# Second layer's first norms, projections and stack moved into the landmark stage's last batch, and two orders split by halves

**Profile.** How to read it: one execution, slowest core, us unless ns; L and a number is a source line. 1 busy time by engine, 2 the same in 40 slices (tenths; PEclk the granted TensorE clock), 3 DMA queues, 4 the chain that set the end, 5 groups by cost and what they waited for, 6 DMA issues and landing times. The chain is left out here.

```text
span 1825.7 us, 41223 instructions
## 1 busy us (share of the span) xinstructions
PE 1616.6 (89%) x15350; PEld 1431.7 (78%) x15350; DVE 1223.6 (67%) x3570; ACT 1108.6 (61%) x2760; POOL 623.8 (34%) x1192
## 2 busy tenths in 40 slices
PE   6766766999999999999999999999957899998875
PEld 5555655999999999998999999999945677776664
DVE  4468874776676677677667757766645677787753
ACT  2378864767766666675766667577633555555542
POOL 1458862222222222222222223232211343443332
PEclk9778986999999999999999999999978999999997
DMA  5479885033113303312320330330003444444430
GB/s 153 132 198 256 242 248 167 25 94 94 45 53 93 88 9 94 94 33 65 94 69 28 94 95 13 85 76 3 2 32 110 139 152 130 135 132 138 139 96 18
DMA packets 100544, 180.81 MB, mean 99 GB/s; under 512 B 16110, under 2 KB 78958, under 8 KB 92494
## 3 DMA queue, kind: packets, MB, share of 16 engines
q1 hardware_dynamic: 99910, 176.60, 34.7%
q10 hardware_dynamic: 432, 1.57, 0.2%
HBM read 110.88 MB, written 78.25 MB: 104 GB/s over the span
## 5 line engine op out<-in xcount | busy, mean ns | idle before, releaser
L965 POOL TENSOR_TENSOR ya<-ey,e 128x32 f32<-128x32 f32 x768 | 283.4, 380 | 752.7 <-ACT e L1002 747.7
L1222 PE MATMUL ps<-ey 128*128 128x144 f32 x3072 | 415.0, 288 | 3.0 <-DVE ey L1096 2.7
L1222 PEld LDWEIGHTS ps<-ey 128*128 128x128 f32 x3072 | 387.4, 190 | 13.7 <-DVE ey L1096 13.1
L1002 ACT ACTIVATE e<-ps 128x288 f32<-128x288 f32 x768 | 296.9, 419 | 143.1 <-PE ps L1222 110.0
L1246 PE MATMUL ps<-gu,e 128*128 128x144 f32 x2560 | 346.5, 289 | 0.4 <-DVE gu L1084 0.4
L1246 PEld LDWEIGHTS ps<-gu,e 128*128 128x128 f32 x2560 | 322.6, 190 | 10.0 <-issue 9.3
L1015 ACT ACTIVATE ey<-ps 128x288 f32<-128x288 f32 x640 | 248.7, 411 | 99.1 <-PE ps L1246 69.2
L1084 DVE SCALAR_TENSOR_TENSOR gu<-ey,e 128x256 f32<-128x256 f32 x640 | 270.6, 423 | 0.0
L1096 DVE SCALAR_TENSOR_TENSOR ey<-ey,ya 128x32 f32<-128x32 f32 x640 | 115.3, 189 | 189.7 <-ACT ey L1015 171.7
L1081 DVE SCALAR_TENSOR_TENSOR gu<-e,ey 128x32 f32<-128x32 f32 x768 | 158.7, 211 | 80.9 <-ACT e L1002 76.7
L1419 ACT ACTIVATE pT<-ps 128x768 f32<-128x768 f32 x128 | 103.7, 811 | 159.8 <-PE ps L1622 159.7
(11 more groups left out here) (195 smaller groups left out, 2954.1 us busy)
## 6 DMA issues: line engine op xcount, KB each, us to landing
k_scratch<-expo SPq DMA_DIRECT2D x16, 1024.0 KB, 4.7
k2n<-k_scratch SPq DMA_DIRECT2D x16, 1024.0 KB, 11.5
qstk<-tok_parts SPq DMA_DIRECT2D x16, 768.0 KB, 5.6
kstk<-tok_parts SPq DMA_DIRECT2D x16, 768.0 KB, 8.3
tok_parts<-partsb SPq DMA_DIRECT2D x32, 384.0 KB, 2.6
tok_parts<-partsb SPq DMA_DIRECT2D x32, 256.0 KB, 2.9
tok_parts<-tok_parts SPq DMA_DIRECT2D x28, 256.0 KB, 7.3
tok_parts<-partsa SPq DMA_DIRECT2D x18, 384.0 KB, 3.0
```

The source lines that it names most:

```text
L965: pool.tensor_tensor(ya[:, a], ey[:, a, :, P:EW], e2[:, a, :, P:EW], ALU.add).then_inc(ya_done, 1)
L1002: act.activation(e2[:, a], prod(a)[:, :, 0:EW], ACT.Copy).then_inc(sq_act, 1)
L1222: last = pe.matmul(prod(a)[:, i, 0:EW], ey[:, a, i, 0:P], ey[:, a, i, :], start=True, stop=True)
```

**Starting point.**

| | us |
|---|---|
| median of 3 runs | 1828.44 |
| lowest, highest | 1821.32, 1829.13 |
| the profiled execution | 1827.4 (span in the trace 1825.7, mean granted clock 0.952) |
| PE, DVE, ACT, POOL busy | 1616.6, 1223.6, 1108.6, 623.8 |

**Task.**

```
h = tokens(x)                                   # embedding, and STFT features of the one-hot signal
h = h + landmark_attention(layernorm(h))        # Q, K, V; landmarks; softmax kernels 1, 2, 3
h = h + ternary_ffn(layernorm(h))               # x @ W.T, W quantized to -1, 0, 1 times a scale
h = h + causal_attention(layernorm(h))          # 16 heads, mask, softmax
h = h + fourier_ffn(layernorm(h))               # real(ifft(fft(x) @ w_complex)) + bias

landmark_attention: kernel_1 @ inv(kernel_2) @ (kernel_3 @ V), where
  V0 = K.T / max(column sums of all of kernel_2)
  six times: V = 0.25 V (13 I - KV (15 I - KV (7 I - KV))), with KV = K @ V
```

**Modification.** In the token block, the last group of embeddings comes after the quantization of the ternary weight:

```diff
-                    for n in range(4, NTILE // 4, 2):
-                        embedded(n)
-
+                    embedded(4)
...
+                    embedded(6)
```

In the second block, the first logits and their maxima are issued one pair of heads at a time, with the logits of kernel 2 between them, and the mixing of the Fourier weights is cut in halves and comes a step later:

```diff
+                    def first_maxima(b, i):
+
+                        if TAIL <= b < NB:
+                            n = (b - TAIL) * 2 + i
+                            out = bank(1, 2)
+                            dve.wait_ge(first_ps, n + 1)
+                            dve.tensor_reduce(nmaxn[:, 0, 2 * n:2 * n + 2], out[:, :, 0:L], axis=AX.X, op=ALU.max, negate=True)
+                            dve.tensor_reduce(nmaxn[:, :, 2 * n:2 * n + 2].rearrange("p c j -> p j c")[:, :, 1:3],
+                                              out[:, :, L:2 * L].rearrange("p j (c n) -> p j c n", c=2),
+                                              axis=AX.X, op=ALU.max, negate=True).then_inc(first_done, 1)
...
                             ln_scale(dve, b + 5, b + 5, ln_rstd_done, y_done)
+                        first_maxima(b, 0)
                         if has(b - 1):
...
-                        if TAIL <= b < NB:
-
-                            for n in range((b - TAIL) * 2, (b - TAIL) * 2 + 2):
-                                out = bank(1, 2)
-                                dve.wait_ge(first_ps, n + 1)
-                                dve.tensor_reduce(nmaxn[:, 0, 2 * n:2 * n + 2], out[:, :, 0:L], axis=AX.X, op=ALU.max, negate=True)
-                                dve.tensor_reduce(nmaxn[:, :, 2 * n:2 * n + 2].rearrange("p c j -> p j c")[:, :, 1:3],
-                                                  out[:, :, L:2 * L].rearrange("p j (c n) -> p j c n", c=2),
-                                                  axis=AX.X, op=ALU.max, negate=True).then_inc(first_done, 1)
+                        first_maxima(b, 1)
...
+                        if TAIL <= b < NB:
+                            first_logits((b - TAIL) * 2)
...
                             transpose_y(pe, yT_ps)
+                        mixing(b, 0)
+                        logits(b + 1, 0)
                         if TAIL <= b < NB:
-                            for n in range((b - TAIL) * 2, (b - TAIL) * 2 + 2):
-                                first_logits(n)
-                        logits(b + 1, 0)
+                            first_logits((b - TAIL) * 2 + 1)
+                        mixing(b, 1)
                         logits(b + 1, 1)
-                        if b in (TAIL - 1, TAIL):
-                            mixing_weights(b - TAIL + 1)
-                        if b == TAIL + 1:
-                            mixed_weights()
```

At the start of the landmark stage, kernel 3's logits and exponentials come before kernel 1's (ACT, then PE):

```diff
                     def first():
                         for g in range(G):
-                            exponentials3(0, g, J * (g % 2))
-                            exponentials1(0, 0, g, J * (g % 2))
-                        copy_y3T(0)
+                            act.wait_ge(t3_ps, g + 1)
+                            act.activation(four(p3, g), bank(2 * g, 2), ACT.Exp, scale=2.0).then_inc(e3_done, 1)
+                        for n, (g, base) in enumerate(FIRST1):
+                            act.wait_ge(st_ps, n + 1)
+                            act.activation(four(p1[0], g), bank(base, 2), ACT.Exp, scale=2.0).then_inc(e1_done, 1)
+                            if n == 0:
+                                copy_y3T(0)
...
                     def first():
+                        pe.wait_ge(shift_loaded, 16 * 3)
+                        pe.wait_ge(nrow_done, 1)
                         for g in range(G):
-                            transposed_logits(0, g, False, J * (g % 2))
-                        kernel3_values(0)
+                            first_transposed3(g)
+                        pe.wait_ge(e3_done, 1)
+                        values_group(0, 0)
+                        for n in range(1, G):
+                            pe.wait_ge(e3_done, n + 1)
+                            first_transposed1(*FIRST1[n - 1])
+                            last = values_group(0, n)
+                        last.then_inc(y3T_ps, 1)
+                        pe.wait_ge(e1_done, 1)
+                        first_transposed1(*FIRST1[3])
```

The second layer's parts and its second stack become views of the tiles of kernels 3 and 1; SP stores the parts and loads the stack in the landmark stage, and POOL makes the reciprocal roots:

```diff
+        p3_flat = p3[:].rearrange("p h l -> p (h l)")
+        q32b = p3_flat[:, 0:1024].rearrange("p (a c l) -> p a c l", a=2, c=2)
+        restb = p3_flat[:, 1024:2048].rearrange("p (a c l) -> p a c l", a=2, c=2)
+        vstb = p3_flat[:, 2048:2560].rearrange("p (t d) -> p t d", t=NT)
+        partsb = p3_flat[:, 2560:4096].bitcast(BF16).rearrange("p (a x c l) -> p a x c l", a=2, x=3, c=2)
+        p1_flat = p1b[:].rearrange("p h l -> p (h l)")
+        stackb = [p1_flat[:, n * 2048:(n + 1) * 2048].bitcast(BF16).rearrange("p (h l) -> p h l", l=L) for n in range(2)]
...
+                    sp.wait_ge(st_ps, NB * G)
+                    sp.wait_ge(layer["q_parts"], 1)
+                    store_groups(sp, tok_parts[1][0, 0], partsb[:, 0], Q_PARTS, layer["parts_stored"])
+                    sp.wait_ge(layer["k_parts"], 1)
+                    store_groups(sp, tok_parts[1][0, 1], partsb[:, 1], K_PARTS, layer["parts_stored"])
+                    sp.wait_ge(layer["parts_stored"], STORES)
+                    for f in range(2):
+                        heads_f = slice(f * HALF * L, (f + 1) * HALF * L)
+                        for a, stack in enumerate((qstk, kstk)):
+                            sp.dma_start(stack[0:STACK].rearrange("p h l -> p (h l)")[:, heads_f],
+                                         tok_parts[1][0, a].rearrange("x (d g) c l -> (x d) (g c l)", d=HD)[:, heads_f])\
+                              .then_inc(layer[f"stk{f}_loaded"], 16)
...
+                    def next_layer(slot):
+
+                        for at, kind, c in ((0, "tern", 0), (3, "attn", 0), (4, "tern", 1), (10, "attn", 1)):
+                            if slot == at:
+                                root(kind, c)
```

ACT's share of the moved work, by slot (0 to 11 are the twelve iterations of the last batch, with .5 after the cube's turn):

```diff
+                    def next_layer(slot):
+
+                        if slot == 2.5:
+                            layer_features(turn3["tern", 0])
+                        if slot == 5.5:
+                            layer_features(turn3["attn", 0])
+                        if slot == 6.5:
+                            copy_part(0, 0, bq[1], layer["q_ps"], layer["q_done"])
+                        if slot == 7:
+                            copy_part(0, 1, bq[1], layer["q_ps"], layer["q_done"])
+                        if slot == 7.5:
+                            copy_part(1, 0, bk[1], layer["k_ps"], layer["k_done"])
+                        if slot == 8:
+                            copy_part(1, 1, bk[1], layer["k_ps"], layer["k_done"])
+                        if slot == 8.5:
+                            act.wait_ge(layer["v_ps"], 1)
+                            act.activation(vstb.rearrange("p t d -> p (t d)"), bank(0), ACT.Copy).then_inc(layer["v_done"], 1)
+                        if slot == 9:
+                            second_part(0)
+                        if slot == 9.5:
+                            layer_features(turn3["tern", 1])
+                        if slot == 10:
+                            second_part(1)
```

DVE's share (`layer_stream` adds the FFN to h, `layer_tokens` normalizes, `layer_remainder` and `layer_third` make the bf16 parts):

```diff
+                    def next_layer(slot):
+
+                        if slot == 0.5:
+                            layer_statistics("tern", 0, h_done, 2)
+                        if slot == 1:
+                            layer_tokens("tern", 0)
+                        if slot == 3.5:
+                            layer_stream(0)
+                            layer_statistics("attn", 0, layer["ffn_done"], 1)
+                        if slot == 4:
+                            layer_tokens("attn", 0)
+                        if slot == 4.5:
+                            layer_statistics("tern", 1, h_done, 2)
+                        if slot == 6:
+                            layer_tokens("tern", 1)
+                        if slot == 7.5:
+                            layer_remainder(0, layer["q_done"])
+                        if slot == 8.5:
+                            layer_remainder(1, layer["k_done"])
+                        if slot == 9.5:
+                            layer_third(0, layer["q_parts"])
+                        if slot == 10.5:
+                            layer_third(1, layer["k_parts"])
+                            layer_stream(1)
+                            layer_statistics("attn", 1, layer["ffn_done"], 2)
+                        if slot == 11:
+                            layer_tokens("attn", 1)
```

PE's share (`layer_features` is four transposes, each projection eight matmuls), and where it is called:

```diff
+                    def next_layer(slot):
+
+                        if slot == 2:
+                            layer_features(turn3["tern", 0])
+                        if slot == 3:
+                            pe.wait_ge(layer["yT_done"], 1)
+                            project_tokens(pe, 1, wt).then_inc(layer["ffn_ps"], 1)
+                        if slot == 5:
+                            layer_features(turn3["attn", 0])
+                        if slot == 6:
+                            pe.wait_ge(layer["yT_done"], 2)
```

(100 more changed lines are left out.)

141 lines of the change are left out of this document (93 added, 48 removed).

**Effect.** The kernel now needs 1.4% less time.

| | before | after |
|---|---|---|
| median | 1828.24 us | 1801.61 us (4 runs, 1798.72 to 1809.31) |
| ratio, 95% interval | | 0.9859 (0.9837 to 0.9882) |
| span of the profiled execution | 1825.7 us | 1801.0 us |
| PE, DVE busy in it | 1616.6, 1223.6 us | 1610.7, 1223.3 us |

The account below looks back on a forecast made before the run. PE was taken to bound the landmark stage, with a serial chain of second-layer steps at low clock behind it. Gains of 19.6 + 6 + 3.5 = 29 us gave a forecast of 1799 us, range 1788 to 1811.

Parts of the forecast that it names:

- The steps that fell away: Between landmark stage and second layer's step -1: dropping steps -3 and -2 takes 36.9 us off the path.
- The price in the last batch: Landmark stage's last batch: moved projections and transposes cost PE 11.3 us, waiting square and cube groups 4 us.
- The head of step -1: Second layer's step -1: clears now at its head, and perhaps a late load of the stack, cost 2 us.
- The junction: Landmark stage's last batch to second layer's step -1: 36.9 - 11.3 - 4 - 2 = 19.6 us gained.
- The second block: Its four steps with first logits: the order split takes 1.5 us off each step's PE wait, 6 us.
- the token block: The token block: its part of the change gives nothing.
- The landmark stage's start: Landmark stage's start: 2.03 us wait for exponentials goes, first squares come about 3.5 us earlier; 3.5 us gained.

**Why the prediction was right in its total, and where its terms were off.**

**The main cause of the gain is the removal of the second layer's two start-up steps, paid for at PE's full-speed price.** Before, from the last landmark batch's first product to the first transposes of the second layer's step -1 it was 98.95 us; after, 77.55. With this move alone undone the kernel took 1819.3 us against 1801.61, so 17.7 of the 26.6 us are its own. Most of the other 9 come from the new order of the second block's last steps.

**The steps that fell away: right.** The forecast took 36.9 us off the path, from the second layer's first instruction to step -1. It was a chain of norm, transpose, projection and split, with PE busy 18.05 of 35 us, and none of it is left between the stages.

**The price in the last batch: right, and for the reason given.** Forecast 11.3 us of PE's work and 4 us of stalls; measured 13.7 us, 67.34 against 53.69. PE's added matmuls are about 10.0 of it: five projections at 1.73 us and three groups of transposes at 0.44 us from start to start (the forecast added durations, which overlap). Most of the rest is longer waits for DVE: 1.29 and 1.11 us ahead of cube groups, where before one of 0.43 stood, and 1.77 ahead of the last thin product, which was 0.72. With 20 of the 40 projection matmuls left out the batch shrank by 4.31 us, five times the 0.86 us that each lost, so the added matmuls cost their full time and fill no waits. DVE and ACT, at 36.7 and 37.8 of 54 us before, had room: 44.8 and 41.4 of 67 us after, 8.1 and 3.6 more where 12 and 7 were forecast.

**The head of step -1: the size was about right, the reason was not named.** The forecast took 2 us for clears and a late load. The output behind the last batch got 1.9 us longer (10.21 against 8.31), of which 1.6 are its product at 3.50 us and not 1.93: the granted clock over it was 1.00 before, 2.4 GHz, and 0.53 here, nearly all of it at 1.2 GHz. The Trainium skill, in "TensorE: Matmul & The Clock Gate", section "What's actually happening", has the slow clock as the default state and activity as what releases it. The traces show both clocks behind such waits, so the waits alone do not settle it. Behind waits of 1.8, 0.5 and 0.7 us the product took 3.50 us in the changed kernel and 1.93 in the one with half of the projections' matmuls. Behind the shorter waits of the kernel before (0.7, 0.5 and 0.4 us) it took 1.93 us there and 3.23 in the kernel with the move undone. So it is not shown that the move made the product slow. The junction as a whole gave 21.4 us where 19.6 were forecast.

**The second block: under-estimated.** Forecast 6 us for the split of the first logits, and nothing from the token block. The landmark stage started 8.9 us earlier (289.30 against 298.21). With the old order of the block's last steps back (the split of the first logits and the place of the mixing together) it started at 296.84 and the kernel took 1808.47 us, 6.9 us more. PE then waited 12.3 us in four places for the maxima of the pair before; with the split it waits 1.4 us there, but 5.9 us for a load (`lmstk`) that neither of the two kernels with the old order waits for. The gain is less than the waits that went, since what PE waits for next then holds it up. The token block's reorder shows no clear gain: the first norm transposes came at 45.11 against 46.08 before, but the seven kernels that share the new order have them anywhere between 44.65 and 46.05.

**The landmark stage's start: this step failed.** Forecast 3.5 us. The reason given was that the wait for exponentials goes and the first squares come earlier. That part held, and the start itself gained 4.7 us: batch 0's first product came 12.7 us behind the second block's last matmul and not 17.4. But nothing reached batch 1. The stack loads of batch 1 may start only when the last transposed logits of batch 0 have read the old stacks; the first was issued at 298.43, and the matmul that needs the last one started at 311.22. Before, the load was issued at 305.86 and the logits were due at 321.60, which was late enough. The new order brings the logits 13.5 us forward and the load only 7.4 (counted from the second block's last matmul the load even goes out 1.5 us later, at 11.1 and not 9.6), so PE waits 3.08 us, and the cube group behind the wait runs near half clock (granted 0.55), 3.85 us and not 2.18. With the old start put back the kernel took 1801.07 us against 1801.61: the gain is given back whole.

**The second layer: the sum left out a loss.** No term was forecast for it from step -1's transposes on, and it took 5.2 us more (453.5 against 448.3 us). Of these, 0.6 us lie in step -1 (24.6 against 24.0). The other 4.6 lie behind it, and there nearly all of it is matmul time: the same 3651 matmuls kept PE busy 368.7 us at a mean granted clock of 0.93, and before 363.9 us at 0.95, while PE's idle time stayed at 60 us. Two changes act in this layer. POOL's memset of the second stack's rows of ones now ran beside DVE's normalization and made PE wait 3.03 us, where before it waited 2.32 us for a load; written earlier, the step was 1.4 us shorter. And the new order of maxima and logits has PE wait 23.8 us for the shift's rows and 2.0 for maxima, where the old one waits 8.8 and 13.7; with the old order back the kernel took 1798.9 us. The matmuls behind step -1 then took 365.6 us at a clock of 0.95, and 366.7 to 371.1 in the six with the new order. That points to the order as part of it, but rests on one profile. Both effects are as small as the spread between runs: from step -1 on it took 449.6 us in a kernel that shares both, and 450.8 with the old order back. Which part of the 5 us is theirs stays open.

By spans the account is 8.9 - 0.4 + 21.4 - 5.2 = 24.7 us; the forecast's was 6 + 3.5 + 19.6 = 29. Its total came out 4.4 us from the spans' gain and 2.4 from the medians' 26.6. That it came so near is in part luck, because an under-estimate of 4.7 us (junction and second block) stood against a gain of 3.5 that did not last and a loss of 5.2 that was left out.

**What to carry to other kernels.**

A start-up chain that leaves PE half idle at a low clock can be worth moving into a stage where PE is nearly always busy. Here the same matmuls cost there their start-to-start time at full clock and some 3 us of longer waits, since the other engines had room and every piece was issued one or two slots behind what it needs. When a stage's start is shortened, look up which load its last reader releases, and whether the wait for that load was hidden by exactly the time that is taken away. And when a reorder removes a wait, look for the one that comes next: here a load took back part of it.

**What was not expected of the hardware.**

One DVE `tensor_scalar` of 128x256 float32, SBUF to SBUF, took 3.61 us where the median of its 88 is 0.41, while POOL wrote 32x4096 bf16 in 3.51 us; the two started together and ended within 0.2 us of each other. With the POOL memset written earlier, DVE's memset beside it took its usual 0.91 us. The Trainium skill, in "SBUF — State Buffer", section "Who interferes with whom", says that a `tensor_scalar` in a two-port mode and a GpSimd instruction exclude each other for the whole instruction, and that a DVE instruction with at most one SBUF input outside these modes does not contend. The traces agree: the 3.61 us fits the first and the 0.91 us the second. Whether the `tensor_scalar` ran in a two-port mode no trace shows.
